# Adding transfers behind clamps, and three small reorderings, in a fused WKV and feed-forward kernel

## The chip, the core and the metric

One core of one Trainium2 chip runs the kernel. The metric is the device time of one execution in microseconds (us). The kernel before was timed three times.

The engines are TensorE (PE, its weight loads shown as PEld), VectorE (DVE), ScalarE (ACT), GpSimd (POOL) and SyncE (SP, which here only issues DMAs). POOL issues DMAs too.

## The reference, cut to what matters

```python
x = x + tanh(g_xattn[0]) * wkv(time_decay, time_first, layernorm(x), ctx)     # 16 batches, 256 tokens, 512 channels
h = layernorm(x)
hidden = fwht(silu(h @ W1.T) * (h @ W3.T))                                    # 2048 wide, Walsh-Hadamard, / sqrt(2048)
x = x + tanh(g_ffn[0]) * (hidden @ W2.T)
```

wkv is a recurrence over the tokens of a batch, kept stable by a running maximum. All inputs and the output are float32.

## The kernel before, in words

**Tiling.** The 4096 tokens go in 8 chunks of 512 (two batches each). The channels lie on the partitions. A chunk passes through a front (token moments, exponentials, two scans, the quotient, the residual x1, its layer norm) and a feed-forward part of 16 hidden tiles of 128 (slots). The front of the next chunk runs beside the feed-forward part of the present one. In the code a `Run` is a chunk: `Run(0)` and `Run(1)` are the two halves of chunk 0, `Run(2)` is chunk 1, and so on to `Run(8)`.

**Precision.** Each float32 operand of a large product is split into a float16 high part and a bfloat16 low part, and each product is three matmuls (L641 to L643, L649 to L651, L710 to L712): high by high, high by low, low by high.

**Chunk 0** uses plain products: `ffn(b)` goes through slots j = 0 to 15; in slot j PE computes the gate tile into the bank `pg`, the linear tile into `pl`, and the down product of tile j - 2. ACT applies silu (L960), DVE multiplies (`times_lin`, L1394), takes the high part (`hidden_hi`, L1401) and the low part (`hidden_lo`, L1415). Slots 0 to 3 of the first half-chunk are done ahead (`ahead(a, 0)` to `ahead(a, 3)`).

**Folding W2.** Before that, the Walsh-Hadamard transform is folded into W2, tile by tile (16 tiles i): PE mixes (`mix_slots`, L616, and `mix_rows`, L624), ACT copies the result to float16 (`tile_hi`, L979), POOL clamps it to the float16 range (`tile_clamp`, L1695), PE subtracts the clamped high part in the accumulating bank (`less_hi`, L632), and ACT copies the rest (`tile_lo`, L983). PE's order is written out by hand (L791 to L847): after `ahead(a, 3)` come `less_hi(11)`, `turn_xn(1)` (L596, transposes of the second half's normalised tokens), `less_hi(12)`, `mix_rows(13)` to `(15)`, and `ffn(b)`. ACT's order (L1161 on) is `tile_lo(11)`, `turned_hi(1)`, `tile_lo(12)`, `tile_hi(13)` to `(15)`, `unit_hi(6)` and `(7)` (L968, float16 copies of W1 and W3), silu. `tile_clamp` is one of the POOL instructions in an order written out at L1772 to L1797.

**Chunks 1 to 7** use products by blocks with 7 instead of 8 multiplications (a Winograd form of Strassen's scheme): `pairs` goes through 8 pairs p of hidden tiles, with products 1 to 7 made by `part`. They need sums of blocks of W1 and W3 and sums of blocks of the normalised tokens.

**The weights' sums.** POOL's DMAs make them in memory, in 4 groups g of two pieces, each for W1 and W3 (w = 0, 1): `copy_group(g)` copies, then `add_first`, `add_second` and `add_third` add with accumulating transfers (L1707, L1718, L1727, L1734). Each of the adding functions waits, ahead of each of its two issues, for the landing of the step before (semaphores `summed[g][w]`), and POOL stands in that wait with all that follows in its order. SP loads the result back (`load_again(n)`, L422; units n = 0 to 3 are of group 0, 4 to 7 of group 1, and so on; it waits for `summed` at 64). DVE splits it (`weight_parts(n)`, L1457 and L1460), and SP stores the split form (`put_sums(n)`, L428). There are three buffers for the loads and two for the split form: `weight_parts(n)` waits for the load n and for the store n - 2. `SUMS_AT` (L65) says in which slot of chunk 0 the parts 0 to 7 are made, `LATE_SUMS` the rest, in the pairs of chunk 1.

**Queues.** SP issues in one fixed order (L484 to L547) and stands in the waits of each step. Towards the end of chunk 0 it reads: `put_sums(5)`, `put_factors(Run(3))` (L454, a store of 1024 numbers of 4 bytes each, which waits for the token chain of chunk 2, started in slot 12), `load_pair(Run(2), 0)` (L443, the ring load that the first pair of chunk 1 needs), `put_sums(6)`, `spread_factors` (L460), loads of sums, `load_pair(Run(2), 1)`.

**The head of chunk 1.** In slots 14 and 15 DVE normalises the tokens (`normalise`), makes four block sums (`sum_blocks`, L1365 to L1371) and low parts: `plain_lo(0)` (L1377), `sums_lo(0)` and `sums_lo(1)` (L1386), `plain_lo(1)`; ACT makes the high parts (`plain_hi`, `sums_hi`, L955). `blocks_lo` counts the low parts. PE's first product of a chunk, `part(run, p, 1, 0, ...)`, needs the first plain part, and the following one, product 5, the first sums. After that DVE begins chunk 2's `scale` (L1234), which needs the spread factors.

Of the kernel before, what the change touches and what calls it, by code (L numbers as in the profile page):

```python
# [21 lines left out]
SLOTS = H // P  # L22
# [39 lines left out]
                num=8, inv=8, over=9, resid=9, mean=(11, 1), centre=10, square=11,  # L62
                sum_var=11, var=(13, 0), rsqrt=13, norm=14, next_tok=12)

SUMS_AT = {5: (0, 1), 8: (2,), 10: (3, 4), 11: (5,), 13: (6,), 14: (7,)}  # L65
LATE_SUMS = {0: (8,), 1: (9,), 2: (10,), 3: (11,), 4: (12, 13), 5: (14, 15)}

BETWEEN = {0: (), 1: (), 2: (10,), 3: (11,), 4: (13,), 5: (15,)}
# [4 lines left out]
def flamingo_block(nc, xt_in, x_in, v_in, w1_in, w3_in, w2_in, mats_in, stage, up_sums, factor_rows, out):  # L73
    with ExitStack() as ctx:
# [133 lines left out]
        gated, hidden = sem("gated"), sem("hidden")  # L208
# [347 lines left out]
        def _(pe):  # L556
# [144 lines left out]
            def part(run, p, i, w, bank, start, stop):  # L701

                for k in range(2):
                    hi, lo = weights(p, i, w, k)
                    ah, al = operand(run, i, k)
                    pe.matmul(bank, hi, ah, start=(start and k == 0), stop=False, skip_group_check=True)  # L710
                    pe.matmul(bank, hi, al, start=False, stop=False, skip_group_check=True)  # L711
                    mm = pe.matmul(bank, lo, ah, start=False, stop=(stop and k == 1), skip_group_check=True)  # L712
                return mm
# [22 lines left out]
            def pair(run, p, front):  # L736

                g = run.pair(p)
                begun = run.is_front(2) and p == 0

                pe.wait_ge(ring_loaded[p % 2], (run.r * (PAIRS // 2) + (p // 2 + 1 - PAIRS)) * 16)
                if p == 0:
                    pe.wait_ge(blocks_lo, run.nth_full(1, 4))
                if begun:
                    pe.wait_ge(gated, Run(1).tile(SLOTS - 1))
                    pe.wait_ge(hidden, Run(1).tile(SLOTS - 1))
                else:
                    pe.wait_ge(acted, g * 4)
                part(run, p, 1, 0, chain[0], True, False)
                part(run, p, 5, 0, fifth[0], False, False).then_inc(product[5][0], 1)  # L750
                if not begun:
                    pe.wait_ge(pair_hidden, g * 3)
                part(run, p, 1, 1, chain[1], True, False)
                part(run, p, 5, 1, fifth[1], False, False).then_inc(product[5][1], 1)
                if begun:
                    pe.wait_ge(hid_hi, Run(1).tile(SLOTS - 1))
                else:
                    pe.wait_ge(pair_hi, g * 2 - 1)
                high_downs(run, p, 1)
                for w in range(2):  # L760
                    pe.wait_ge(kept1, g * 2 + (1 + w))
                    part(run, p, 6, w, chain[w], False, False).then_inc(product[6][w], 1)
                part(run, p, 2, 0, second[0], True, True)
                part(run, p, 2, 1, second[1], False, True).then_inc(product[2][1], 1)
                if p == 0:
                    pe.wait_ge(blocks_lo, run.nth_full(3, 4))
                for w in range(2):
                    pe.wait_ge(kept6, g * 2 + (1 + w))
                    part(run, p, 7, w, chain[w], False, False).then_inc(product[7][w], 1)
                if not begun:  # L770
                    pe.wait_ge(pair_hi, g * 2)
                high_downs(run, p, 0)
                if front and p == 4:
                    mean_full(front_of(run))
                for w in range(2):
                    pe.wait_ge(joined, g * 6 + (3 + w))
                    part(run, p, 3, w, fifth[w], False, True)
                    part(run, p, 4, w, chain[w], False, True).then_inc(product[4][w], 1)
                if front and p == 5:
                    var_full(front_of(run))  # L780
                if begun:
                    pe.wait_ge(hid_lo, Run(1).tile(SLOTS - 1))
                else:
                    pe.wait_ge(pair_lo, g * 2)
                low_downs(p, pair_down)
# [75 lines left out]
        def _(act):  # L861
# [91 lines left out]
            def sums_hi(run, m):  # L953
                act.wait_ge(xsum, run.nth_full(2 * m + 1, TERMS))
                act.copy(sum_parts(xsh, run.par, m), ea[:, 4 * m:4 * m + 4, 1:ROW]).then_inc(blocks_hi, 1)  # L955
# [29 lines left out]
            def ffn(run):  # L985

                ahead = Run(2, 1)
                for j in range(SLOTS):
                    silu(run, j)
                    if j == 0:  # L990
                        for i in range(13, TILES):
                            tile_lo(i)
                    for n in unit_slot.get(j, ()):
                        unit_hi(n)
                    if at(j, "tok_norm"):
                        tok_normalise(ahead)
                    for m, spot in enumerate(FIRST_AT["exps"]):
                        if spot[0] == j:
                            exps(ahead, m)
                    if at(j, "scan_b"):  # L1000
                        token_share(ahead, ea, scan_b, own_b)
                    if at(j, "log"):
                        logs(ahead)
                    if at(j, "scan_a"):
                        token_share(ahead, v, scan_a, own_a)
                    if at(j, "inv"):
                        inverses(ahead)
                    if at(j, "square"):
                        squares(ahead)
                    if at(j, "rsqrt"):  # L1010
                        rstd_guess(ahead)
                        rstd_begin(ahead)
                    if at(j, "norm"):
                        blocks_ready(ahead)
                        plain_hi(ahead, 0)
                        sums_hi(ahead, 0)
                        sums_hi(ahead, 1)
                        plain_hi(ahead, 1)

            def keep_first(run, p):  # L1020

# [153 lines left out]
        def _(dve):  # L1175
# [287 lines left out]
            def ffn(run):  # L1463

                ahead = Run(2, 1)
                for j in range(SLOTS):
                    if at(j, "norm"):
                        normalise(ahead)
                    if at(j, "tok"):
                        tok_moments_of(ahead)  # L1470
                    if at(j, "weigh"):
                        weigh(ahead)
                    if at(j, "scan_b"):
                        scan(ahead, ea, eb, scan_b)
                    if at(j, "den"):
                        with_share(ahead, ea, eb, own_b, den_done)
                    if at(j, "scan_a"):
                        scan(ahead, v, bv, scan_a)
                    if at(j, "num"):
                        with_share(ahead, v, bv, own_a, num_done)  # L1480
                    if at(j, "over"):
                        over(ahead)
                        for b in range(NB):
                            over_last(ahead, b)
                    if j == SLOTS - 1:
                        plain_lo(ahead, 0)
                        sums_lo(ahead, 0)
                    hidden_tile(run, j)
                    hidden_lo(run, j)
                    if at(j, "resid"):  # L1490
                        residual(ahead, 0)
                        residual(ahead, 1)
                        channel_sum(ahead, 0)
                    if at(j, "centre"):
                        centre(ahead)
                    for n in unit_slot.get(j, ()):
                        unit_lo(n)
                    if at(j, "rsqrt"):
                        var_plus_eps(ahead)
                    for n in SUMS_AT.get(j, ()):  # L1500
                        weight_parts(n)
                    if at(j, "sum_var"):
                        channel_sum(ahead, 1)
                    if at(j, "next_tok"):
                        tok_moments_of(Run(3, 0))
                    if at(j, "rsqrt"):
                        refine(ahead)
                    if at(j, "norm"):
                        sum_blocks(ahead)
                sums_lo(ahead, 1)  # L1510
                plain_lo(ahead, 1)
# [154 lines left out]
        def _(pool):  # L1666
# [114 lines left out]
            pool.wait_ge(rows_mm, 2 * KT)  # L1781
            for j in range(0, 2):
                hidden_lo(Run(0), j)
            add_second(0)
            add_first(1)
            for i in range(11, 13):
                tile_clamp(i)
            for j in range(2, 4):
                hidden_lo(Run(0), j)
            for i in range(13, TILES):  # L1790
                tile_clamp(i)
            add_third(0)
            ffn()
            pairs(Run(2, 1, 0))
# [54 lines left out]
```

## Time and profile before

| | us |
|---|---|
| median of 3 runs | 1048.92 (1047.85 to 1051.85) |
| the profiled execution | 1049.68 |
| its span in the trace | 1047.9 |
| PE busy | 992.5 (95%) |
| DVE busy | 802.5 (77%) |
| ACT busy | 439.9 (42%) |
| POOL busy | 254.5 (24%) |

The span is from the first to the last instruction of the program; the time of the execution has a little around it. Times in the views are from the span's start. A busy time of PE counts slow matmuls as busy. The share of the busy time is a mean over stages with different limits: chunk 0 with the folding of W2 takes about the first 207 us, the pair stages the rest.

### The profile page before, as it was taken

The numbers are of one execution on the slowest core, as the hardware profiler recorded it, in microseconds if no ns is written. First come the engines' busy times: TensorE is split into PE (matmuls) and PEld (weight loads), VectorE is DVE, ScalarE is ACT, GpSimd is POOL, SyncE is SP. The second block draws the span as 40 slices with busy tenths as digits, with TensorE's granted clock in tenths as the row PEclk, the third lists the DMA queues.
The fourth block names the chain that finished last, engine by engine and source line by source line (L and its number), as shares of the span: only waits on it lengthen the run. The fifth ranks groups of instructions, "written<-read, shape, count | busy, mean of one in ns | idle before, by whom it ended". The sixth has DMA issues, their size and how long they took to land.

```text
span 1047.9 us, 17438 instructions
## 1 busy us (share of the span) xinstructions
PE 992.5 (95%) x6922; PEld 692.4 (66%) x6988; DVE 802.5 (77%) x1304; ACT 439.9 (42%) x736; POOL 254.5 (24%) x196
## 2 busy tenths in 40 slices
PE   5759999899999999999999999999999999999998
PEld 4546444466677777777777677777777677777775
DVE  7957798999998994999679994999679994754333
ACT  6845561356144433545244433545244433522221
POOL 1433221003322223123222224122232224111111
PEclk9989999999999999999999999999999999999999
DMA  9699998675865545454635545554645533444331
GB/s 352 225 339 328 311 277 262 157 298 214 295 223 182 201 171 200 169 203 157 218 149 182 201 161 202 168 205 156 225 152 182 200 111 133 162 185 156 119 144 41
DMA packets 47042, 210.03 MB, mean 200 GB/s; under 512 B 9328, under 2 KB 26864, under 8 KB 36336
## 3 DMA queue, kind: packets, MB, share of 16 engines
q1 hardware_dynamic: 38128, 192.13, 50.4%
q0 software_dynamic: 8832, 16.78, 7.2%
q8 instruction: 55, 0.90, 0.3%
q14 instruction: 27, 0.22, 0.1%
HBM read 183.70 MB, written 41.97 MB: 215 GB/s over the span
## 4 chain that ended last, share of the span: by engine, by line
PE 67%; DVE 19%; issue 6%; ACT 3%; DMA 3%; POOL 0%; DVEq 0%; ACTq 0%
PE pl L712 8%; PE pl L710 8%; PE pl L711 8%; PE po L722 7%; PE po L724 7%; PE pg L710 6%; PE pg L712 6%; PE pg L711 6%; PE po L733 4%; PE po L731 3%; DMA up_sums<-w_t 3%; DVE x L1438 2%; DVE work L1611 2%; DVE bv L1291 1%; DVE eb L1287 1%
## 5 line engine op out<-in xcount | busy, mean ns | idle before, releaser
L1762 POOL TENSOR_TENSOR work<-work 128x512 bf16<-128x512 f32 x112 | 163.7, 1462 | 638.6 <-DVE work L1611 638.6
L722 PE MATMUL po<-work,w 128*128 128x512 f16 x456 | 173.2, 380 | 2.1 <-DVE x L1438 1.2
L724 PE MATMUL po<-work,w 128*128 128x512 f16 x456 | 172.8, 379 | 0.0
L1056 ACT ACTIVATE work<-work 128x256 f32<-128x256 f32 x168 | 68.4, 415 | 210.3 <-DVE work L1518 210.2
L1518 DVE TENSOR_TENSOR work<-pl,wts 128x256 f32<-128x256 f32 x168 | 65.3, 416 | 80.9 <-PE pl L712 78.1
L710 PE MATMUL pg<-wts 128*128 128x256 f16 x448 | 122.5, 273 | 4.9 <-DVE work L1518 4.9
L710 PE MATMUL pl<-xn,wts 128*128 128x256 f16 x448 | 122.4, 273 | 0.0
L711 PE MATMUL pl<-wts 128*128 128x256 bf16 x448 | 122.4, 273 | 0.0
L712 PE MATMUL pl<-wts 128*128 128x256 f16 x448 | 122.4, 273 | 0.0
L711 PE MATMUL pl<-xn,wts 128*128 128x256 bf16 x448 | 122.4, 273 | 0.0
L712 PE MATMUL pl<-xn,wts 128*128 128x256 f16 x448 | 122.4, 273 | 0.0
L710 PE MATMUL pl<-wts 128*128 128x256 f16 x448 | 122.4, 273 | 0.0
L712 PE MATMUL pg<-wts 128*128 128x256 f16 x448 | 122.4, 273 | 0.0
L711 PE MATMUL pg<-wts 128*128 128x256 bf16 x448 | 122.4, 273 | 0.0
L1611 DVE TENSOR_SCALAR work<-work 128x512 f16<-128x512 f32 x112 | 90.5, 808 | 7.9
L733 PE MATMUL po<-work,w 128*128 128x512 bf16 x228 | 86.4, 379 | 2.9
L1030 ACT COPY wts<-pg 128x512 f32<-128x512 f32 x56 | 32.6, 582 | 121.2 <-PE pg L712 121.2
L722 PEld LDWEIGHTS po<-work,w 128*128 128x128 f16 x456 | 44.6, 98 | 53.0 <-DVE x L1438 10.1
L724 PEld LDWEIGHTS po<-work,w 128*128 128x128 bf16 x456 | 44.7, 98 | 39.4
L1518 DVE TENSOR_TENSOR work<-pg,early 128x256 f32<-128x256 f32 x56 | 23.6, 422 | 55.6 <-PE pg L712 54.8
L710 PE MATMUL pg<-xn,wts 128*128 128x256 f16 x224 | 61.3, 274 | 4.8 <-DVE work L1394 3.4
L731 PE MATMUL po<-work,w 128*128 128x512 bf16 x172 | 65.2, 379 | 0.0
(207 smaller groups left out, 2136.4 us busy)
## 6 DMA issues: line engine op xcount, KB each, us to landing
wts<-up_stage SPq DMA_DIRECT2D x56, 2048.0 KB, 8.0
up_stage<-wts SPq DMA_DIRECT2D x8, 1024.0 KB, 10.3
up_stage<-wts SPq DMA_DIRECT2D x16, 512.0 KB, 5.8
ev<-ctx_t SPq DMA_DIRECT2D x7, 1024.0 KB, 11.4
xin<-x_t SPq DMA_DIRECT2D x7, 1024.0 KB, 6.8
bv<-x_tok SPq DMA_DIRECT2D x7, 1024.0 KB, 9.4
out_t<-x SPq DMA_DIRECT2D x7, 1024.0 KB, 5.0
wts<-up_sums SPq DMA_DIRECT2D x11, 512.0 KB, 9.0
```

The lines of the kernel that those rows point to most:

```text
L710: pe.matmul(bank, hi, ah, start=(start and k == 0), stop=False, skip_group_check=True)
L711: pe.matmul(bank, hi, al, start=False, stop=False, skip_group_check=True)
L712: mm = pe.matmul(bank, lo, ah, start=False, stop=(stop and k == 1), skip_group_check=True)
L722: pe.matmul(po[:, d, :], w2h[:, j, d * P:d * P + P], hh[:, b, :], start=start, stop=False, skip_group_check=True)
L724: pe.matmul(po[:, d, :], w2l[:, j, d * P:d * P + P], hh[:, b, :], start=False, stop=False, skip_group_check=True)
L731: pe.matmul(po[:, d, :], w2h[:, j + 1, d * P:d * P + P], hl[:, b + 1, :], start=False, stop=False, skip_group_check=True)
L733: pe.matmul(po[:, d, :], w2h[:, j, d * P:d * P + P], hl[:, b, :], start=False, stop=((p - 1) % PAIRS == PAIRS - 1), skip_group_check=True) ...
L1030: act.copy(early1[:, w, :], chain_fifth[w]).then_inc(kept1, 1)
L1056: act.activation(sg[:, slot, cols], src, ACT.Silu, scale=(1.0, -1.0)[slot]).then_inc(acted, 1)
L1518: dve.tensor_tensor((sg, hf)[w][:, slot, b * T:b * T + T], bank, other, ALU.add).then_inc(joined, 1)
L1611: dve.tensor_scalar(hh[:, 2 * (p % 2) + slot, :], hf[:, slot, :], F16_MAX, -F16_MAX, ALU.min, ALU.max).then_inc(pair_hi, 1)
L1762: pool.tensor_tensor(hl[:, b, :], hf[:, slot, :], hh[:, b, :], ALU.subtract).then_inc(pair_lo, 1)
```

## The change

It has four parts.

1. `SUMS_AT`: part 3 of the weights' sums is made in slot 9 instead of 10, part 6 in slot 12 instead of 13, part 7 in slot 13 instead of 14.
2. PE, first products of a chunk: the first product waits for the first low part alone, and the fifth for the second. At the very first pair, the wait for the last hidden tile of chunk 0 stands ahead of the second product of kind 1 instead of the first.
3. The last slot of chunk 0: ACT makes the sums' high parts behind the last silu, and DVE makes hidden tile 15 ahead of the first two low parts.
4. POOL: `add_second(0)` and `add_first(1)` stand behind the last clamps of W2 and the low parts of hidden tiles 2 and 3.

```diff
-SUMS_AT = {5: (0, 1), 8: (2,), 10: (3, 4), 11: (5,), 13: (6,), 14: (7,)}
+SUMS_AT = {5: (0, 1), 8: (2,), 9: (3,), 10: (4,), 11: (5,), 12: (6,), 13: (7,)}
@@ pair (PE)
                 if p == 0:
-                    pe.wait_ge(blocks_lo, run.nth_full(1, 4))
+                    pe.wait_ge(blocks_lo, run.nth_full(0, 4))
                 if begun:
                     pe.wait_ge(gated, Run(1).tile(SLOTS - 1))
-                    pe.wait_ge(hidden, Run(1).tile(SLOTS - 1))
                 else:
                     pe.wait_ge(acted, g * 4)
                 part(run, p, 1, 0, chain[0], True, False)
+                if p == 0:
+                    pe.wait_ge(blocks_lo, run.nth_full(1, 4))
                 part(run, p, 5, 0, fifth[0], False, False).then_inc(product[5][0], 1)
-                if not begun:
+                if begun:
+                    pe.wait_ge(hidden, Run(1).tile(SLOTS - 1))
+                else:
                     pe.wait_ge(pair_hidden, g * 3)
                 part(run, p, 1, 1, chain[1], True, False)
@@ ffn (ACT)
                     if at(j, "norm"):
                         blocks_ready(ahead)
                         plain_hi(ahead, 0)
-                        sums_hi(ahead, 0)
-                        sums_hi(ahead, 1)
-                        plain_hi(ahead, 1)
+                sums_hi(ahead, 0)
+                sums_hi(ahead, 1)
+                plain_hi(ahead, 1)
@@ ffn (DVE)
+                    hidden_tile(run, j)
                     if j == SLOTS - 1:
                         plain_lo(ahead, 0)
                         sums_lo(ahead, 0)
-                    hidden_tile(run, j)
                     hidden_lo(run, j)
@@ order of POOL
             for j in range(0, 2):
                 hidden_lo(Run(0), j)
-            add_second(0)
-            add_first(1)
             for i in range(11, 13):
                 tile_clamp(i)
             for j in range(2, 4):
                 hidden_lo(Run(0), j)
             for i in range(13, TILES):
                 tile_clamp(i)
+            add_second(0)
+            add_first(1)
             add_third(0)
             ffn()
```

## Rows read from the trace of the kernel before

**Rows 1.** The waits of PE, 0 to 240 us: engine, line, releaser: total, times, longest

```profile
PE po L632 <- POOL w L1695: 10.5, 2, 9.5
```

**Rows 2.** POOL's timeline: start, length, line, work, idle time before it and its releaser

```profile
62.06 0.92 POOL L1727 DMA_DIRECT2D up_sums<-up_sums  x1 [2.40 <-DMA up_sums<-w_t]
...
77.76 1.30 POOL L1718 DMA_DIRECT2D up_sums<-w_t  x1 [1.73 <-DMA up_sums<-w_t]
78.42 1.87 POOL L1695 TENSOR_SCALAR w<-w 128x512 f16<-128x512 f16 x2
...
86.51 1.87 POOL L1734 DMA_DIRECT2D up_sums<-up_sums  x2
```

**Rows 3.** PE's timeline at the two stalls

```profile
70.04 0.27 PE L643 MATMUL pl<-xn,wts 128*128 128x256 f16 x1
79.78 0.61 PE L632 MATMUL po<-w,minus 128*128 128x512 f16 x1 [9.47 <-POOL w L1695]
...
206.93 0.37 PE L710 MATMUL pg<-xn,wts 128*128 128x256 f16 x1 [3.44 <-DVE work L1394]
```

**Rows 4.** ACT's timeline around the first stall

```profile
67.35 1.08 ACT L979 CAST w<-po 128x512 f16<-128x512 f32 x2
...
80.42 0.58 ACT L983 CAST w<-po 128x512 bf16<-128x512 f32 x1 [11.00 <-PE po L632]
...
85.77 1.05 ACT L968 CAST wts<-psum 128x1024 f16<-128x1024 f32 x1
```

**Rows 5.** Windows: stretch, length, busy time of five engines, PE's clock, DMA share, GB/s

```profile
70.00:80.00 10.00, 0.53 (x4) 0.24 (x3) 0.72 (x2) 0.00 (x0) 4.45 (x6) 0.62 1.00 318
206.00:216.00 10.00, 9.07 (x51) 6.33 (x52) 9.62 (x12) 2.08 (x6) 0.00 (x0) 0.68 1.04 420
```

**Rows 6.** Single DMAs issued at 62.06, 99.37, 101.96, 151.46, 188.47, 199.52: us to landing

```profile
up_sums<-up_sums POOLq DMA_DIRECT2D x1, 256.0 KB, 19.5
...
wts<-up_sums SPq DMA_DIRECT2D x1, 512.0 KB, 10.3
...
wts<-up_sums SPq DMA_DIRECT2D x1, 512.0 KB, 14.5
...
up_stage<-wts SPq DMA_DIRECT2D x1, 512.0 KB, 9.7
...
wts<-up_stage SPq DMA_DIRECT2D x1, 2048.0 KB, 17.5
...
wts<-factor_rows SPq DMA_DIRECT2D x1, 512.0 KB, 9.3
```

**Rows 7.** DVE's timeline: weight parts 1 and 7, the mean, sums_lo(0), scale

```profile
124.41 0.69 DVE L1457 TENSOR_SCALAR wts<-wts 128x1024 f16<-128x1024 f32 x1
...
169.00 2.35 DVE L1333 TENSOR_TENSOR eb<-x,pst 128x1024 f32<-128x1024 f32 x2 [2.52 <-PE pst L603]
...
199.43 0.69 DVE L1457 TENSOR_SCALAR wts<-wts 128x1024 f16<-128x1024 f32 x1
...
204.96 1.22 DVE L1386 TENSOR_TENSOR wts<-ev,wts 128x1024 bf16<-128x1024 f32 x1
...
209.98 2.36 DVE L1234 TENSOR_TENSOR ev<-xin,wts 128x1024 f32<-128x1024 f32 x2
```

**Rows 8.** SP's timeline: issues of load_again(0) and (1), load_pair, spread_factors

```profile
99.37 2.91 SPq L422 DMA_DIRECT2D wts<-up_sums  x2
...
188.47 0.39 SPq L443 DMA_DIRECT2D wts<-up_stage  x1
...
199.52 0.32 SPq L460 DMA_DIRECT2D wts<-factor_rows  x1
```

**Rows 9.** POOL's DMA queue, 77.5 to 85, then 85 to 105 us: packets, MB, share of the engines

```profile
q0 software_dynamic: 967, 0.96, 79.6%
...
q0 software_dynamic: 1090, 1.06, 33.0%
```

**Rows 10.** PE's timeline at the head of a later chunk

```profile
448.64 0.38 PE L733 MATMUL po<-work,w 128*128 128x512 bf16 x1
448.86 0.27 PE L710 MATMUL pg<-xn,wts 128*128 128x256 f16 x1
```

## The prediction

> **What bounds the kernel now.** I looked first for where TensorE (PE), the busiest engine, is held up before chunk 1's pair stage, since from there on it runs nearly without gaps. The waits of PE up to 240 us name one item that is larger than the rest: less_hi (L632) waits for POOL's clamp (L1695), 9.5 us at its longest [rows 1]. POOL's timeline shows why the clamp is late [rows 2]. POOL issues the first adding transfer of add_second(0) at 62.06, then stands before three further transfers, each behind the landing of another one; only after the last issue of add_first(1) (77.76, 1.30 long) do clamps 11 and 12 run at 78.42, though ACT had made their inputs by 68.4 [rows 4]. PE stops at the end of 70.04 + 0.27 and resumes at 79.78 [rows 3]. ACT stands before L983 for 11.00 us, and its first unit_hi after that is at 85.77 [rows 4]. So all of TensorE, ACT and VectorE (DVE) hangs on DMA landings that none of these three needs yet. What follows the stall is slow too: the granted clock is 0.62 on the mean from 70 to 80 us [rows 5], so PE was down at 1.2 instead of 2.4 GHz when it resumed.
>
> The second stall is at the head of chunk 1's pair stage: PE is idle 3.44 us before 206.93, ended by hidden tile 15 (L1394) [rows 3], and the granted clock is 0.68 from 206 to 216 [rows 5].
>
> **The change, part by part.**
>
> *A: POOL's order.* add_second(0) and add_first(1), four DMA issues, move behind clamps 11 to 15 and hidden_lo of tiles 2 and 3. Clamps 11 and 12 then only wait for ACT's tile_hi and are done near 69.7, before PE's 70.31. The stall's 9.5 us goes. In addition the six steps from less_hi(11) to unit_hi(6) took 85.77 - 79.78 = 6.0 us with slow matmuls and waits behind them; eight transposes, three mix_rows and two less_hi at full clock in the same order I estimate at 4.6 (half of the matmul time in this stretch goes, and ACT's copies, about 0.5 us each, then set the pace). unit_hi(6) comes at 70.3 + 4.6 = 74.9, so compute from there runs **10.8 us** earlier. Bounds: 9.5 (the stall alone) and 11.3 (the steps in 4.1, were ACT's pace no limit). The four issues themselves, 0.9 to 1.3 us each [rows 2], are on POOL alone and now stand behind everything that PE waits for. What is late next: of the DMA landings that compute needs up to slot 5, the nearest is the token load of chunk 1, and it follows the compute, as SP issues it behind turn_xn. hidden_lo(2) and (3) come earlier than before and are needed later, so they cost nothing.
>
> *B: the sums' landing.* Group 0's add_second no longer starts at 62.06, but near 76. It had little from that early start: its first transfer took from 62.06 to about 81.6 (19.5 us, [rows 6]), because the copy of group 1 stood before it in the same queue, and add_third(0) was issued only at 86.51 since the clamps were in the way [rows 2]. Behind the change add_third(0) follows its landing at once. But the compute wants the result 10.8 us earlier. weight_parts(1) runs at 124.41 on DVE [rows 7], so it will want its rows at 113.6; load_again(1) was issued at about 101.96 (the second of the two in [rows 8]) and took 14.5 us [rows 6], so it landed at 116.5. Were it to land then again, DVE would stand **2.9 us** in slot 5, where its scans set ACT's and PE's pace. From below the cost is 0: SP's queue ahead of these loads (the puts of the plain pieces) also starts 10.8 us earlier. Between the two I take **1.5**. weight_parts(0) fits: its load landed at 99.37 + 10.3 = 109.7 [rows 6, 8], wanted at 111.8. The upper end is that the landing slides by all of add_second's delay, 14 us: 17 us of wait.
>
> What speaks against a cheap B is a queue share. From 77.5 to 85 us POOL's queue had 79.6% of the DMA engines, when SP's had little to move; from 85 to 105, beside SP's puts, 33.0% [rows 9]. SP's burst now starts near 72, into POOL's good stretch. The Trainium skill, in DMA: Bandwidth & Descriptors, section "Queues, rings and completion order", says that each DMA engine goes round between the queues that have work for it, packet by packet. By that rule the 7.5 good microseconds fall to the shared rate, which is the first rival below; the rows agree with the rule.
>
> *C: weight parts 3, 6 and 7 one slot earlier.* DVE idles 2.52 us at 169.00 before the mean [rows 7]; part 3 (1.9 us, two instructions) falls into that gap, and the slots behind it run 1.9 us earlier until part 6 takes these back ahead of the token moments. The rows of the mean, the token chain and put_factors stand where they stood. Part 7 leaves slot 14, where it ran at 199.43 [rows 7], and frees 1.9 us there (in D). Its cost is nearness: part 5 and part 6 reuse a buffer whose store is issued only about 8 us before. The store of part 2 took 9.7 us on a busy queue [rows 6], some 2 us more than that; from below the wait is none, if the store lands within the 8. I take **0.5**.
>
> *D: last slot and first products.* DVE does hidden tile 15 before the two low parts, ACT does silu 15 before the sums' high parts, and PE waits for one low part before its first product, and for sums_lo(0) before the fifth. Hidden 15 began when sums_lo(0) ended, at 204.96 + 1.22 = 206.2 [rows 7]. Without part 7 (1.9) and the two low parts (1.2 each) ahead of it, it begins at 201.9 and takes 1.2 with its clamp; the first low part then ends at 204.3, and by DVE PE could start there. But the first product also needs the ring's load: issued at 188.47 [rows 8], 17.5 us to landing [rows 6], that is 205.97. That load follows the factor store, which follows the token chain, and none of these moves. So PE starts near 206.05 instead of 206.93: **0.9 us**. The scale step (L1234, 209.98) then waits for the spread factors, 199.52 + 9.3 = 208.8 [rows 6 to 8], which allows 1.2 and no more. A gap nearly as long as before remains, so I keep the half clock behind it. Bounds: 0 and 4.2 (the load earlier, and the full clock kept). The later chunks gain nothing from the finer wait: the first product of a chunk begins without an idle bracket behind the low products before it [rows 10]; the six starts are alike.
>
> Sum: 10.8 - 1.5 - 0.5 + 0.9 = **9.7 us**. The profiled execution took 1049.68, so 1040.0 by it; it lies 0.8 over the median of 1048.92, so 1039.2 for the median. Nothing behind chunk 1's start depends on absolute time: what comes earlier there ends earlier.
>
> **The rivals.**
>
> *The sums eat most of it.* By the queue shares, 7.5 us at 33% instead of 79.6% leave POOL 3.5 us of full work behind, or 10.6 us at 33%. Added to add_third's landing that is up to 9 us more wait at part 1; with SP's burst over sooner some 7 us in all. For it: the DMA engines were already full from 70 to 80 us, share 1.00 [rows 5]. Against: add_third is issued without its old pause. That gives 10.8 + 0.9 - 0.5 - 7 = 4.2: 1044.7. Chance 0.20.
>
> *Slower.* add_second's whole delay of 14 us arrives at load_again(1): it lands at 130.5, DVE stands 17 us at part 1, and with it PE. From a wait over 11 us on the change loses; here 1048.9 + 5.8 = 1054.7. For it: the issue does move by 14. Against: the copy ahead of it in the queue landed only at about 77.5 (POOL's 1.73 us wait before 77.76 [rows 2] ended then). Chance 0.04.
>
> *More.* The ring's load lands earlier, PE's gap stays short and the clock full: 4.2 in D, nothing lost in B and C: 15.0, 1034. For it: the gap gets shorter in any case. Against: the load hangs on the token chain. Chance 0.12.
>
> *The change does not do what it says.* PE stops at another item at 70.3, turn_xn or less_hi(12) say, and only 2 us come back: 1047. Against it: ACT's next copy and PE itself were both released by this one item [rows 1, 4]. Chance 0.04.
>
> **How the numbers follow.** The forecast has 0.60 and runs from 1036.5 (no waits, bounds of A and D) to 1041.5. A measurement of this kernel can tell about 0.5%, 5.2 us, from no change, so faster means below 1043.7. The forecast, "more", and half of "the sums eat most" lie there: 0.82. Within 0.5% lie the other half and most of the void change, 0.13; slower 0.05. The range of 1034.5 to 1045 leaves out the slower case, the void one, the longer half of the sums' waits and a little at the fast end, together 0.2.
>
> **What would show it.** Step A: no wait of PE for L1695, the clamps near 68 to 76, and L968 for unit 6 near 75. Step B: an idle bracket before part 1 on DVE (L1457) near 113 to 117, ended by the load of up_sums; its length is the term. Step C: no idle before L1457 in slots 11 and 12. Step D: PE's first L710 released by the ring's load, the gap 2 to 3 us, and the clock at half for some 6 us. I am wrong if the stall at 70 stays, if DVE stands for more than 4 us at part 1, or if the pair stage starts at 195 us or earlier, or after 200.

## The result, and the profile after

The median after the change is 1047.25 us (1044.55 to 1049.25, 21 runs), beside 1049.05 us (1047.01 to 1052.5, 21 runs) before it in the same measurement: a ratio of 0.9978, with an interval from 0.9969 to 0.9987. The change gains 1.8 us where 9.7 were forecast, and the time lies outside the predicted range. The execution profiled after took 1045.90 us with a span of 1044.1, so the two profiled executions are 3.8 us apart, where the medians are 1.8 apart.

All times below are from the span's start. What both kernels do alike starts 0.8 us later in the trace after (the same matmul of L641 at 68.33 against 67.52), and lines behind L754 have moved by 3 (L1695 is now L1698, L1457 is L1460).

The stall at 70 us is gone. POOL's timeline after, to be held against [rows 2], has the clamps first and the adding transfers behind them (start, length, line, work, idle time before it and its releaser):

```profile
68.84 1.32 POOL L1698 TENSOR_SCALAR w<-w 128x512 f16<-128x512 f16 x2 [8.36 <-ACT w L982]
...
76.27 1.91 POOL L1730 DMA_DIRECT2D up_sums<-up_sums  x2
77.47 3.37 POOL L1721 DMA_DIRECT2D up_sums<-w_t  x2
87.33 0.89 POOL L1737 DMA_DIRECT2D up_sums<-up_sums  x1 [6.48 <-DMA up_sums<-up_sums]
91.41 0.88 POOL L1737 DMA_DIRECT2D up_sums<-up_sums  x1 [3.19 <-DMA up_sums<-up_sums]
```

Clamps 11 and 12 now wait only for ACT, and PE runs through less_hi(11) at 70.97 without a pause. PE's timeline after, beside [rows 3]:

```profile
70.86 0.27 PE L643 MATMUL pl<-xn,wts 128*128 128x256 f16 x1
70.97 0.38 PE L632 MATMUL po<-w,minus 128*128 128x512 f16 x1
...
96.96 0.66 PE L572 MATMUL pst<-mats,bv 128*128 128x128 f32 x4 [2.04 <-ACT bv L868]
...
133.39 0.59 PE L641 MATMUL pg<-xn,wts 128*128 128x512 f16 x1 [4.29 <-ACT work L963]
...
205.33 0.28 PE L710 MATMUL pg<-xn,wts 128*128 128x256 f16 x1 [3.05 <-DMA wts<-up_stage]
```

ACT's first unit_hi shows what the compute has won: 75.53 against 85.77 [rows 4], so 10.2 us, or 11.0 with the later start of this trace.

```profile
71.38 0.58 ACT L986 CAST w<-po 128x512 bf16<-128x512 f32 x1 [1.14 <-PE po L632]
...
75.53 1.05 ACT L971 CAST wts<-psum 128x1024 f16<-128x1024 f32 x1
```

Where the lead goes is read on DVE's timeline after: each bracket that names a DMA is a piece of it given back.

```profile
119.25 0.69 DVE L1460 TENSOR_SCALAR wts<-wts 128x1024 f16<-128x1024 f32 x1 [5.06 <-DMA wts<-up_sums]
...
174.41 0.69 DVE L1460 TENSOR_SCALAR wts<-spare 128x1024 f16<-128x1024 f32 x1 [2.36 <-DMA up_stage<-wts]
...
187.03 0.16 DVE L1201 SCALAR_TENSOR_TENSOR tiny<-moments,tiny 128x4 f32<-128x4 f32 x1
...
208.24 2.36 DVE L1237 TENSOR_TENSOR ev<-xin,wts 128x1024 f32<-128x1024 f32 x2 [1.09 <-DMA wts<-factor_rows]
```

Windows of the trace after, as in [rows 5] (stretch, length, busy time of five engines, PE's clock, DMA share, GB/s):

```profile
70.00:80.00 10.00, 10.00 (x72) 7.44 (x70) 5.33 (x9) 8.25 (x15) 6.98 (x10) 1.00 0.94 382
98.00:102.00 4.00, 4.00 (x13) 1.47 (x11) 0.07 (x1) 3.24 (x4) 0.00 (x0) 0.57 1.12 284
130.00:140.00 10.00, 6.61 (x18) 2.44 (x19) 9.00 (x8) 6.64 (x8) 0.89 (x1) 0.66 1.12 297
206.00:216.00 10.00, 9.72 (x74) 6.95 (x72) 8.87 (x13) 6.28 (x10) 0.00 (x0) 1.00 1.04 425
```

So the ledger of the lead, over the trace before, runs like this.
- 10.2 us at unit_hi(6), and still 10.1 when PE reaches L572 (96.96 against 107.09).
- 8.4 us at the next hidden tile. Behind its 2.04 us of idle time PE got the half clock (0.57 from 98 to 102); in the profiled execution before, 1.91 us of idle time at the same place left the clock at 1.00. The half clock is 1.7 us of this piece, the longer gap 0.1.
- 3.3 us at part 0 (119.25 against 122.55), after the 5.06 us wait for the load of the sums. PE runs dry for 4.29 us soon after (133.39) and has the half clock again, but the lead on DVE is 3.1 at part 1 (121.32 against 124.41) and still 3.1 at part 2 (146.40 against 149.48), so DVE loses nothing by it.
- 0.64 us at the end of the token chain (187.03 against 187.67), after the 2.36 us wait for a store at part 5.
- 1.6 us at chunk 1's first product (205.33 against 206.93), as 1.0 us comes back at the head.
- 3.8 us at the end: the clock stayed whole from 206 to 216 in this execution, which adds 2.2.

The transfers behind these waits, as in [rows 6]: add_third(0)'s first, load_again(0), the store of part 3 and the ring's load, issued at 87.33, 107.11, 163.47 and 187.83 (us from issue to landing at the end of each row):

```profile
up_sums<-up_sums POOLq DMA_DIRECT2D x1, 256.0 KB, 19.7
...
wts<-up_sums SPq DMA_DIRECT2D x1, 512.0 KB, 12.1
...
up_stage<-wts SPq DMA_DIRECT2D x1, 512.0 KB, 10.8
...
wts<-up_stage SPq DMA_DIRECT2D x1, 2048.0 KB, 17.5
```

And the DMA queues after the change, from 76.5 to 86 us and then from 82 to 98 (packets, MB, share of the engines, which is packet time and can add up to more than 100%; the hardware queue is SP's):

```profile
q1 hardware_dynamic: 703, 3.11, 85.7%
q0 software_dynamic: 279, 0.27, 19.1%
...
q1 hardware_dynamic: 823, 4.74, 75.6%
q0 software_dynamic: 819, 0.81, 31.4%
```

Before, POOL's queue passed 1213 packets and 1.20 MB from 76.5 to 86 us (79.6% from 77.5 to 85 [rows 9]), most of it from 82 to 86, when SP's queue passed 8 packets.

### The profile page after: what moved, and what is told of

Its sections match the earlier page's. It is cut to its first block, busy times and chain, and to the rows that moved or that the text cites. A ratio compares the mean times of both kernels' runs of the same rounds, so it can differ in the third digit from the quotient of the medians.

```text
span 1044.1 us, 17437 instructions
## 1 busy us (share of the span) xinstructions
PE 995.2 (95%) x6922; PEld 692.8 (66%) x6988; DVE 802.4 (77%) x1304; ACT 440.0 (42%) x736; POOL 254.7 (24%) x196
## 4 chain that ended last, share of the span: by engine, by line
PE 65%; DVE 18%; DMA 8%; issue 6%; ACT 3%; POOL 0%; DVEq 0%; ACTq 0%; SPq 0%
PE pl L712 8%; PE pl L710 8%; PE pl L711 8%; PE po L722 7%; PE po L724 7%; PE pg L710 6%; PE pg L711 6%; PE pg L712 6%; PE po L733 4%; DMA up_sums<-up_sums 3%; PE po L731 3%; DVE x L1441 2%; DVE work L1614 2%; DVE eb L1290 2%; DVE bv L1294 2%
## 6 DMA issues: line engine op xcount, KB each, us to landing
wts<-up_sums SPq DMA_DIRECT2D x11, 512.0 KB, 10.8
```

## The experiments

Each was timed in five rounds beside the kernel before on the same chip; its median was 1048.01 us (23 runs) beside the first four and 1048.91 us (11 runs) beside the last four. Kernel 3 means the kernel of experiment 3, and so on. The quoted expectations use short names: Q says that POOL's transfers, beside SP's earlier burst and behind one another in POOL's queue, land late and so make the wait at part 0; S that the small edits make it; T that it comes from add_second(0) being issued 14 us later, whatever is in the queue; R that at the head of chunk 1 PE waits for the ring's load behind the factor store; and W that the store of part 3 lands late because it stands behind the loads of tokens.

**1. POOL's order alone**: the kernel before with part 4 of the change and nothing else.

```diff
-            add_second(0)
-            add_first(1)
             for i in range(11, 13):
                 tile_clamp(i)
...
             for i in range(13, TILES):
                 tile_clamp(i)
+            add_second(0)
+            add_first(1)
             add_third(0)
```

> POOL's new order alone, all else as before. Theory Q (POOL's transfers share the DMA engines with SP's puts, which start 10 us earlier, so add_third(0) lands late): the stall at 70 us goes, DVE still stands some 5 us before weight part 0 near 114 to 119, the head of chunk 1's pair stage is as before (an idle gap of some 3.4 us and the half clock behind it), and the sum is 10 - 2 - 5 = about 3 us earlier at that head: 1045 to 1047 us. Rival S (the late sums come from the earlier slots of SUMS_AT and the other small edits): no wait at part 0, 8 us or more gained, 1041 or less.

1047.61 us (1044.97 to 1049.48), a ratio of 0.9991 [0.9979, 1.0003]: no difference that can be told, and a little over the 1045 to 1047 that Q expected. DVE's timeline of this kernel, in the lines of before, has both waits:

```profile
120.04 0.75 DVE L1457 TENSOR_SCALAR wts<-wts 128x1024 f16<-128x1024 f32 x1 [6.13 <-DMA wts<-up_sums]
...
175.81 0.69 DVE L1457 TENSOR_SCALAR wts<-spare 128x1024 f16<-128x1024 f32 x1 [1.08 <-DMA up_stage<-wts]
```

So the wait at part 0 belongs to POOL's order, and S falls. The small edits have a share in the wait at part 5 at most (1.08 here, 2.36 with them).

**2. The small edits alone**: parts 1 to 3 of the change, with POOL's order of before.

```diff
+            add_second(0)
+            add_first(1)
             for i in range(11, 13):
                 tile_clamp(i)
...
             for i in range(13, TILES):
                 tile_clamp(i)
-            add_second(0)
-            add_first(1)
             add_third(0)
```

> The three small edits alone, POOL in the order of before. Theory Q: the stall of 9.5 us at 70 is there, no wait at part 0, and only the head of chunk 1's pair stage changes, where PE waits for the ring's load instead of hidden tile 15: 0.9 us earlier, up to 4 where the clock stays full: 1046 to 1048.5. Rival S: the small edits make the waits on the sums themselves, DVE stands several us at a weight part in slots 5 to 12, time at or over 1050.

1048.74 us, a ratio of 1.0002 [0.999, 1.0014]: they gain nothing by themselves. No wait for the sums stands at part 0. PE's timeline shows something else:

```profile
75.63 0.61 PE L632 MATMUL po<-w,minus 128*128 128x512 f16 x1 [5.49 <-POOL w L1698]
...
206.07 0.31 PE L710 MATMUL pg<-xn,wts 128*128 128x256 f16 x1 [3.62 <-DMA wts<-up_stage]
```

Nothing ahead of the stall differs from the kernel before, and yet it is 5.49 us long here and 9.47 in [rows 3]. Its length hangs on DMA landings that vary between executions: add_second(0)'s second transfer could go out at 68.11 here and at 72.14 before. This execution led by 3.5 us at 88.53 (92.00 before) and by 0.9 at the first product, so this lead melted as well.

**3. add_third(0) ahead of add_first(1)**, in the changed kernel.

```diff
             add_second(0)
-            add_first(1)
             add_third(0)
+            add_first(1)
             ffn()
```

> The changed kernel, with add_third(0) issued ahead of add_first(1). Theory Q, in its form that add_third(0) stands in POOL's queue behind add_first(1)'s 1 MB at a third of the engines: add_third(0) lands near 98 to 101 instead of 107, the load of part 0 lands before 113, DVE's wait of 5.1 us before part 0 goes, time about 4 to 5 us under the changed kernel: 1042 to 1043. Rival T (the result is late because add_second(0) is issued 14 us later, whatever is in the queue): the wait at part 0 stays over 3 us, time within 1.5 us of the changed kernel's 1047.3.

1041.01 us (1038.28 to 1043.13), a ratio of 0.9923 [0.9905, 0.9941]. POOL's timeline of this kernel:

```profile
86.53 0.87 POOL L1737 DMA_DIRECT2D up_sums<-up_sums  x1 [9.17 <-DMA up_sums<-up_sums]
90.59 0.87 POOL L1737 DMA_DIRECT2D up_sums<-up_sums  x1 [3.18 <-DMA up_sums<-up_sums]
91.15 2.98 POOL L1721 DMA_DIRECT2D up_sums<-w_t  x2
```

add_third(0) is issued no earlier than in the changed kernel (86.53 against 87.33, which is the shift between the two traces: the clamps stand at 68.02 against 68.84), but its first transfer lands after 12.0 us instead of 19.7. Nothing but the queue ahead of it was changed: add_first(1), 1 MB, now comes behind. SP's load_again(0) is issued at 98.61 and takes 6.7 us, and part 0 runs without a wait. DVE's timeline:

```profile
111.61 0.69 DVE L1460 TENSOR_SCALAR wts<-wts 128x1024 f16<-128x1024 f32 x1
...
167.01 0.69 DVE L1460 TENSOR_SCALAR wts<-spare 128x1024 f16<-128x1024 f32 x1 [2.81 <-DMA up_stage<-wts]
...
203.65 2.36 DVE L1237 TENSOR_TENSOR ev<-xin,wts 128x1024 f32<-128x1024 f32 x2 [3.91 <-DMA wts<-factor_rows]
```

At part 0 the whole lead is there, 122.55 - 111.61 = 10.9 us. Q holds, and T falls in its strict form. Behind part 0 the next two landings take their share: 2.81 us for the store, and 3.91 for the spread factors, as the ring's load, too, lands only at 199.5.

**4. SP's puts of two plain pieces behind the loads of the sums**, with POOL's order as changed.

```diff
             put_plain(3)
-            put_plain(4)
-            put_plain(5)
             for n in range(0, 3):
                 load_again(n)
+            put_plain(4)
+            put_plain(5)
```

> The changed kernel, with SP's puts of plain pieces 4 and 5 (2 MB) behind the loads of sums 0 to 2. Theory Q: with 2 MB less beside them POOL's transfers move faster from 84 on, add_third(0) lands some 4 us earlier, the wait before part 0 falls to 1 us or less, time 3 to 5 us under the changed kernel: 1042 to 1044. Rival T: add_third(0) lands as late as before, the wait stays at 4 us or more, time 1047 to 1048.

1041.73 us (1040.93 to 1043.94), a ratio of 0.993 [0.9913, 0.9948]. DVE's timeline:

```profile
114.59 0.69 DVE L1460 TENSOR_SCALAR wts<-wts 128x1024 f16<-128x1024 f32 x1 [1.57 <-DMA wts<-up_sums]
117.17 0.69 DVE L1460 TENSOR_SCALAR wts<-wts 128x1024 f16<-128x1024 f32 x1 [0.62 <-DMA wts<-up_sums]
```

With two of SP's large stores out of the way, add_third(0)'s first transfer lands after 15.9 us instead of 19.7, and the same order in POOL's queue costs 2.2 us instead of 5.1 (more than the 1 us expected). So most of the wait needs both: a megabyte ahead of add_third in its own queue, and SP's burst beside it.

**5. The ring's load ahead of the factor store**, in the changed kernel.

```diff
             put_sums(5)
-            put_factors(Run(3))
             load_pair(Run(2), 0)
+            put_factors(Run(3))
             put_sums(6)
```

> The changed kernel, with the ring load of chunk 1's first pair issued ahead of the factor store instead of behind it. Theory R (at the head of chunk 1 the ring's load, stuck behind the factor store of 1024 small packets, is what PE waits for, and the new order of DVE's last slot can't show): PE's gap there falls from 3.05 us to 1 or 2, released by DVE, the clock stays full in it, and scale no longer waits for the spread factors: 1.5 to 3.5 us under the changed kernel, 1044 to 1046. Rival: DVE's own work (scale, part 8) sets the next joins, so the earlier start of PE is lost at once: 1046.5 to 1048.

1045.7 us, a ratio of 0.9967 [0.9954, 0.998]. The ring's load is issued at 178.96, 8.9 us earlier than in the changed kernel, and lands after 11.9 us instead of 17.5, and PE's timeline shows the gap at the head halved:

```profile
205.77 0.27 PE L710 MATMUL pg<-xn,wts 128*128 128x256 f16 x1 [1.49 <-issue]
```

The wait at part 0 (6.00 us) is still there, as it should be, so this edit alone gains little over the change.

**6. Both**: add_third(0) first, and the ring's load first (the edits of 3 and 5 together).

> add_third(0) ahead of add_first(1), and the ring load ahead of the factor store. Theory R: PE's gap of 4.7 us and DVE's wait of 3.9 us for the spread factors, both seen with add_third(0) ahead alone, go or fall under 2: 1037 to 1039. Rival: the two gains overlap, 1040 to 1042.

1038.4 us (1037.57 to 1039.22), a ratio of 0.9895 [0.9882, 0.9909]: 10.5 us under the kernel before and the fastest version here. DVE's timeline:

```profile
113.65 0.69 DVE L1460 TENSOR_SCALAR wts<-wts 128x1024 f16<-128x1024 f32 x1
...
167.33 0.69 DVE L1460 TENSOR_SCALAR wts<-spare 128x1024 f16<-128x1024 f32 x1 [1.08 <-DMA up_stage<-wts]
```

and PE's at the head of chunk 1:

```profile
196.68 0.27 PE L710 MATMUL pg<-xn,wts 128*128 128x256 f16 x1 [1.49 <-issue]
```

The first product comes 10.2 us earlier than before (206.93), with the clock at 1.00 from 196 to 204.

**7. The store of part 3 ahead of the loads of tokens**, in kernel 6, against the wait that was left.

```diff
             load_again(5)
-            load_x(2)
-            load_tokens(2)
             put_sums(3)
             load_again(6)
+            load_x(2)
+            load_tokens(2)
             put_sums(4)
```

> As the kernel with both of these, and SP's store of part 3 and its next load of sums ahead of the loads of x and of the tokens for chunk 2. Theory W (DVE's wait of 2.8 us before part 5 is for that store, which stands behind 2 MB of loads): the wait falls under 0.5 and the time by 1 to 2.5 us below the kernel with both. Rival: the store is slow because POOL's transfers share the engines, the wait stays over 2 us, time the same.

1042.48 us (1039.2 to 1042.77), a ratio of 0.9927 [0.9913, 0.9942]: 4.1 us slower than kernel 6. DVE's timeline:

```profile
165.78 0.69 DVE L1460 TENSOR_SCALAR wts<-spare 128x1024 f16<-128x1024 f32 x1
...
176.73 0.69 DVE L1460 TENSOR_SCALAR wts<-wts 128x1024 f16<-128x1024 f32 x1 [5.21 <-DMA up_stage<-wts]
```

The wait at part 5 goes, as W says, but the loads now stand ahead of the store of part 4: it took 12.8 us from 163.80, and part 6 waits 5.21. PE then ran dry for 4.72 us at 191.00. The expected gain did not come.

**8. `SUMS_AT` of before**, in kernel 6.

```diff
-SUMS_AT = {5: (0, 1), 8: (2,), 9: (3,), 10: (4,), 11: (5,), 12: (6,), 13: (7,)}
+SUMS_AT = {5: (0, 1), 8: (2,), 10: (3, 4), 11: (5,), 13: (6,), 14: (7,)}
```

> As the kernel with both, with parts 3, 6 and 7 in the slots of before. Theory: with the ring's load out of the way DVE sets the start of chunk 1's pair stage, so part 7 in slot 14 puts it 1.9 us later, while the wait before part 5 is shorter: 0 to 2 us over the kernel with both. Rival: the slots are of no account, within 0.5 us of it.

1041.48 us (1040.98 to 1042.36), a ratio of 0.9926 [0.9914, 0.9937]: 3.1 us slower than kernel 6, where 0 to 2 were expected. Part 5 waits 2.67 us instead of 1.08, and PE's gap at the head is 3.36 instead of 1.49, with part 7 (1.9 us) in slot 14 again:

```profile
199.75 0.37 PE L710 MATMUL pg<-xn,wts 128*128 128x256 f16 x1 [3.36 <-issue]
```

1.6 and 1.9 make 3.5, near the 3.07 by which this product is later than in kernel 6. So the earlier slots are worth something in kernel 6; in kernel 2, where PE waits 3.62 us for the ring's load, the small edits gained nothing.

## Why the prediction was wrong

**Step A (POOL's order, 10.8) held in the trace.** The profiled pair shows 10.2, or 11.0 without the shift of the start, and kernel 3 carried 10.9 as far as part 0. But the stall came from a single execution. Kernel 2's profile has 5.49 us of it, with nothing changed that could shorten it, so for the medians A may have been worth less than the profiled pair says; the runs do not tell by how much.

**Step B (the sums' landing, 1.5, upper row 2.9) is the step that failed.** "Behind the change add_third(0) follows its landing at once" was true of the issue (87.33, nearly where it was before) and missed the queue. add_first(1) stands ahead of add_third(0) in both kernels; before, its two transfers took 10.7 and 14.0 us, and the first had landed when add_third(0) went out; now they took 24.7 and 27.6, and both were still on their way. add_third(0)'s first transfer landed at 107.0 instead of at 96.3 before. That made 5.06 us of wait, and 6.13 with POOL's order alone. The forecast took the old duration of the load and slid it; it should have laid out POOL's queue transfer by transfer behind 76 us, at the share that the queue gets beside SP's burst. That was the first rival, "the sums eat most of it" (7 us in all), with a chance of 0.20. Its mechanism, POOL's queue slowed beside SP's earlier burst, is one half of what the runs show (kernel 4); the other half, the megabyte ahead of add_third(0) in its own queue (kernel 3), it does not name, and its 1044.7 lies under the measured time too. Its argument against itself, that add_third goes out without its old pause, was no defence.

The Trainium skill, in DMA: Bandwidth & Descriptors, section "Queues, rings and completion order", says that an engine takes turns between the queues with work, a packet at a time. The rows agree in their counts: from 82 to 98 us, when both queues had work throughout, 819 packets of POOL's queue passed beside 823 of SP's. But POOL's packets held 1 KB and SP's nearly 6 KB on the mean, so POOL's queue moved 0.81 MB in these 16 us beside SP's 4.74; before, from 82 to 86 us, it moved 0.78 MB in 4 us with the engines almost to itself. (The 279 packets beside 703 from 76.5 to 86 are no count of turns: from 76.5 to 80 us none of POOL's passed, as its first transfer was issued only at 76.27.) The prediction's reading that SP's queue "had little to move" from 77.5 to 85 us holds from 82 us on only; over the whole stretch it moved 1.01 MB.

**Step C (the stores, 0.5) was mis-sized.** 2.36 us at part 5, a little over the upper bound of 2; kernel 1, with the old slots, has 1.08, kernel 3 has 2.81. The store of part 3 took 10.8 us, longer than the 9.7 that stood for it. Kernel 7 shows that the loads of tokens ahead of it have a part in that, and that moving them only moves the wait.

**Step D (the head, 0.9) held**: PE's first product was released by the ring's load, which took the same 17.5 us, and 1.0 us came back. What the prediction had not seen is that the load's place behind the factor store can be changed (kernel 5: issued at 178.96 instead of 187.83, landed after 11.9 us). Its clause on the half clock behind the gap missed: the clock stayed at 1.00 here.

**A loss in no term**: 1.8 us at the 2.04 us gap, 1.7 of them by the half clock from 98 to 102. And the lower end of the forecast's range does not follow from its terms: with no waits and the bounds of A and D, 11.3 and 4.2, the sum is 15.5 us, so 1033.4 and not 1036.5.

Counted along the profiled pair: 10.2 - 1.8 - 5.1 - 0.2 - 2.4 + 1.0 + 2.2 = 3.9, the 3.8 of the spans within rounding. The medians say 1.8. Part of this difference goes with the clock: 6 of the 21 runs after the change, the profiled one among them, have a mean granted clock of 0.995 or more and a median of 1045.7; the other 15 have 0.992 to 0.994 and a median of 1048.0. The kernel before has 0.995 or more in 2 of its 34 runs beside the experiments. So the 2.2 us that the whole clock gave at the head of chunk 1 were in part luck of the profiled execution. At which places the other runs lost the clock is not on record; that remains open. What is shown is that the change's gain was there and was given back at landings: with two lines moved, on POOL and on SP, it is 10.5 us in place of 1.8.

## What to carry to other kernels

When a stall ahead of a chain of transfers is taken away, everything behind it asks for its data earlier by the same amount, and each landing with less slack than that takes a piece back in turn; list these landings with their slack before adding up a gain. A transfer that is moved is a place in a queue as well as an issue: ask which bytes now stand ahead of the transfer that someone waits for, and whose burst runs beside it. Two queues that take turns by packets do not share the bytes evenly: here 1 KB packets beside 6 KB ones left 0.81 of 5.55 MB. Where two groups of work share a queue, finish the group that is needed first before the next group starts, and where a store that waits for late work stands ahead of a load that does not, put the load first.

## What the runs showed of the hardware beside that

- About 2 us of idle time of PE before the same matmul (L572) was followed by the half clock in some executions and not in others: 0.57 from 98 to 102 after 2.04 us in the changed kernel, 1.00 after the same 2.04 us in kernel 3 and after 1.91 us in the execution before. At chunk 1's head 3.05 us of idle time left the clock whole after the change, where 3.44 us had been followed by 0.68 [rows 3, 5].
- The ring's load of 2 MB took 17.5 us right behind the factor store (18.0 to 19.1 in kernels 1, 2 and 3), and ahead of it 11.9, 13.3 and 11.2 us (kernels 5, 6 and 8) but 17.4 in kernel 7. So the factor store, 1024 numbers of 4 bytes each, is not the only thing that slows the load; what else does, and what the store itself costs, is not shown.
